# One identity group of sixty products replaced by three of twelve, and the five instruction queues of a gated cross-attention block put in another sequence

**Profiler page.** The page is one execution under the profiler, slowest core; times in us unless marked ns, Lnnn a source line. Parts: engine busy times, 40 slices in busy tenths (PEclk is TensorE's granted clock), DMA queues, the critical chain, the costliest instruction groups (busy, mean ns, idle before and its releaser), DMA issues.

```text
span 163.3 us, 3468 instructions; the slowest of 8 cores (159.5 to 163.3 us)
## 1 busy us (share of the span) xinstructions
PE 136.7 (84%) x1322; PEld 103.0 (63%) x1322; DVE 116.5 (71%) x255; ACT 83.0 (51%) x177; POOL 66.6 (41%) x77
## 2 busy tenths in 40 slices
PE   5808979799997997999769997898299389999992
PEld 5707955475444773786328783564098189999991
DVE  0557989959999968778987479898702865896311
ACT  3007999871595868537868658564000017652000
POOL 2024651310600099339964970412960799100000
PEclk9995799999999999699965999789857959999999
DMA  4899999999732895199000001000020000000110
GB/s 102 194 219 280 398 345 261 285 322 262 205 96 69 285 295 191 22 277 222 24 4 2 0 0 56 4 0 2 4 52 5 0 4 0 6 0 4 54 30 28
DMA packets 5896, 18.82 MB, mean 115 GB/s; under 512 B 1246, under 2 KB 2142, under 8 KB 4856
## 3 DMA queue, kind: packets, MB, share of 16 engines
q1 hardware_dynamic: 5880, 18.61, 39.6%
HBM read 15.06 MB, written 0.46 MB: 95 GB/s over the span
## 4 chain that ended last, share of the span: by engine, by line
PE 48%; DVE 32%; issue 6%; DMA 4%; POOL 4%; ACT 3%; SPq 1%; DVEq 0%; POOLq 0%; ACTq 0%
PE ps_fill L510 24%; DVE row_max L923 6%; PE ps_exp L640 5%; PE ps_pv L659 5%; PE ps_score L612 4%; DMA work<-ctx_in 4%; PE ps_fill L717 4%; PE ps_pv L542 4%; DVE o_norm L943 3%; DVE stats L872 2%; POOL rstd L1034 2%; DVE ctx_t L336 2%; DVE wk_parts L366 2%; DVE k_stage L334 2%; DVE wqo_parts L914 2%
## 5 line engine op out<-in xcount | busy, mean ns | idle before, releaser
L923 DVE TENSOR_REDUCE row_max<-ps_score 112x2 f32<-112x750 f32 x32 | 29.9, 935 | 10.4 <-PE ps_score L612 10.2
L799 ACT ACTIVATE work<-ps_exp 125x448 f32<-125x448 f32 x48 | 24.1, 543 | 16.0 <-PE ps_exp L640 14.0
L366 POOL TENSOR_TENSOR wk_parts<-work 125x224 f32<-125x224 f32 x22 | 16.2, 752 | 31.3 <-ACT work L799 24.1
L510 PE MATMUL ps_fill<-wv_parts,ctx_t 128*125 128x256 f16 x144 | 20.1, 299 | 0.2 <-DVE k_stage L334 0.2
L389 POOL TENSOR_SCALAR w_raw<-w_raw,inverse_scale 128x1024 int32<-128x1024 f32 x16 | 20.1, 1260 | 0.0
L510 PEld LDWEIGHTS ps_fill<-wv_parts,ctx_t 128*125 128x125 f16 x144 | 18.5, 153 | 1.0 <-issue 0.5
L510 PE MATMUL ps_fill<-ctx_t,wk_parts 128*128 128x375 f16 x96 | 17.3, 324 | 1.6 <-DVE wk_parts L914 0.9
L640 PE MATMUL ps_exp<-q_stack,k_stack 100*128 100x224 f16 x96 | 16.1, 282 | 1.1 <-ACT q_stack L789 1.0
L817 ACT ACTIVATE x_normed<-w_raw 128x1024 f32<-128x1024 f32 x16 | 16.8, 1051 | 0.3
L612 PE MATMUL ps_score<-k_stage,q_stage 32*112 32x375 f16 x64 | 12.2, 379 | 3.4 <-DVE row_max L923 3.2
L717 PE MATMUL ps_fill<-x_t,w_ternary 128*128 128x112 f16 x256 | 14.4, 224 | 0.7 <-ACT x_t L823 0.7
(11 more groups left out here) (122 smaller groups left out, 217.8 us busy)
## 6 DMA issues: line engine op xcount, KB each, us to landing
w_raw<-w1t SPq DMA_DIRECT2D x4, 1024.0 KB, 20.7
w_raw<-w2t SPq DMA_DIRECT2D x4, 1024.0 KB, 7.7
k_stack<-k_stage SPq DMA_DIRECT2D x24, 93.8 KB, 4.9
w_raw<-w_k SPq DMA_DIRECT2D x2, 512.0 KB, 11.2
w_raw<-w_q SPq DMA_DIRECT2D x2, 512.0 KB, 13.6
w_raw<-w_v SPq DMA_DIRECT2D x2, 512.0 KB, 17.1
w_raw<-w_o SPq DMA_DIRECT2D x2, 512.0 KB, 24.0
work<-ctx_in SPq DMA_DIRECT2D x3, 224.0 KB, 4.8
```

The costliest lines, as they stand in the source:

```text
L366: on.tensor_tensor(folds[:, i % PROBS, :], probs[:, i % PROBS, 0:NQ], probs[:, i % PROBS, NQ:2 * NQ], ALU.add).then_inc(step_done["fold", ...
L510: done = pe.matmul(out_ap, left(a, c), right(b, c), start=first and n == 0, stop=last and n == total - 1)
L799: on.activation(probs[:, i % PROBS, :], ps_exp[0:KR, i % 3, 0:2 * NQ], ACT.Exp, scale=EXP_SCALE).then_inc(exp_done, 1)
L923: on.tensor_reduce(row_max[:, c, t, s, 2 * pair:2 * pair + 2], ps_score[0:HQ, :, 0:KH], AX.X, ALU.max) \
```

**Timings so far.**

| | before |
| --- | --- |
| median of 3 runs | 166.81 us (166.53 to 167.13) |
| the profiled execution | 165.09 us |
| its span, slowest core | 163.3 us (cores: 159.5 to 163.3) |
| TensorE busy | 136.7 us, 84% |
| VectorE busy | 116.5 us, 71% |
| ScalarE busy | 83.0 us, 51% |
| GpSimd busy | 66.6 us, 41% |
| granted TensorE clock, mean of the slowest core | 0.906 |

**Task.**

```python
q, c = layer_norm(layernorm(x), gq, betq), layer_norm(ctx, gkv, betkv)
Q, K, V = q @ Wq + bq, c @ Wk + bk, c @ Wv + bv           # 16 heads of 32
attn = softmax(Q K^T * 32 ** -0.5)
x = x + tanh(g_xattn) * ((attn @ V) @ Wo + bo)
ternary = lambda W: clip(round(W / (mean(abs(W)) + 1e-5)), -1, 1)
h = relu(layernorm(x) @ ternary(W1).T + b1)               # 2048 wide
out = x + tanh(g_ffn) * (h @ ternary(W2).T + b2)
```

**Change tried.**

`warm.2` with its sixty products is dropped. A new kind of step, `busy`, issues twelve identity products into a bank of `ps_fill`, where nothing reads them: `busy.3` ahead of `cx.6`, `busy.0` between `score.12` and `expo.3`, and `busy.5` between `yt.0` and `f1.0`. The lists of all five queues stand in another sequence, and some steps go to another engine (`fold`, `acc`, `w_hi`, `xx_hi`, and others). Arithmetic, sizes and buffers stay as they are. In the diff the lists of TensorE and VectorE are cut, and that of ScalarE is left out.

```diff
@@ -41,7 +41,8 @@
 EPS = 1e-5
 SPLIT_ROWS = 3 * HD
 STACK_ROWS = SPLIT_ROWS + HC
-WARM_PRODUCTS = (70, 50, 60)
+WARM_PRODUCTS = {0: 70, 1: 50}
+FEW_PRODUCTS = 12
 PIECES = 16
 PIECE = DC * F // 8
 DMA_ROWS = KR // 16 * 16
@@ -55,57 +56,57 @@
 SHIFT = 24.0
 
 SP_STEPS = """
-    ctx.0 cols.0 ctx.1 ctx.2 ctx.3 ctx.4 w.0 x.0 w.1 w.2 gates.0 w.3 w.4 ff.0 ff.1 w.5 ff.2 w.6 w.7 ff.3 ks.0 qs.0
-    rows.0 ff.4 ff.5 ff.6 ff.7 ks.1 bo.0 b2.0 store.0 store.1 store.2 store.3
+    ctx.0 ctx.1 cols.0 ctx.2 ctx.3 ctx.4 w.0 x.0 w.1 w.2 w.3 w.4 gates.0 ff.0 w.5 ff.1 rows.0 ff.2 w.6 ff.3 ks.0 ff.4
+    w.7 qs.0 ff.5 ff.6 ks.1 ff.7 bo.0 b2.0 store.0 store.1 store.2 store.3
 """
 
 PE_STEPS = """
-    warm.0 cx.0 cx.1 cx.2 cx.3 warm.1 cx.4 cx.5 cx.6 k.0 cx.7 k.1 k.2 k.3 xx.0 xx.1 xx.2 k.4 k.5 gate.0 xx.3 k.6 k.7
...
-    score.31 expo.32 pv.6 thr.1 expo.33 expo.34 expo.35 pv.7 mr.3 expo.36 expo.37 expo.38 pv.8 expo.39 expo.40 expo.41
-    op0.0 expo.42 expo.43 op0.1 pv.9 expo.44 expo.45 op0.2 expo.46 expo.47 op1.0 pv.10 pv.11 warm.2 op0.3 op1.1 op1.2
-    op1.3 yt.0 f1.0 f1.1 f1.2 yt.1 f1.3 f1.4 f1.5 f1.6 f1.7 f2.0 f2.1 f2.2 f2.3
+    warm.0 cx.0 cx.1 cx.2 cx.3 warm.1 cx.4 cx.5 busy.3 cx.6 k.0 cx.7 k.1 k.2 k.3 xx.0 xx.1 xx.2 k.4 k.5 gate.0 xx.3
+    k.6 k.7 q.0 q.1 score.0 q.2 score.1 q.3 score.2 k.8 score.3 k.9 k.10 score.4 k.11 score.5 k.12 score.6 k.13
+    score.7 k.14 score.8 k.15 score.9 v.0 mr.0 score.10 v.1 score.11 expo.0 expo.1 expo.2 score.12 busy.0 expo.3
+    expo.4 score.13 expo.5 thr.0 score.14 v.2 score.15 expo.6 expo.7 v.3 score.16 expo.8 expo.9 pv.0 score.17 mr.1
...
+    expo.30 expo.31 score.31 v.11 pv.6 thr.1 expo.32 expo.33 expo.34 mr.3 expo.35 pv.7 op0.0 expo.36 expo.37 expo.38
+    pv.8 expo.39 expo.40 expo.41 expo.42 expo.43 expo.44 pv.9 expo.45 op1.0 op0.1 expo.46 expo.47 pv.10 pv.11 op0.2
+    op0.3 op1.1 op1.2 op1.3 yt.0 busy.5 f1.0 f1.1 f1.2 yt.1 f1.3 f1.4 f1.5 f1.6 f1.7 f2.0 f2.1 f2.2 f2.3
 """
...
 DVE_STEPS = """
...
-    clip.4 fold.47 acc.40 fold.46 clip.5 o_lo.5 take.6 o_lo.6 take.7 op.0 o_lo.7 st2.0 clip.6 refine2.0 norm2.0 op.1
-    clip.7 yt_lo.0 st2.1 clip.8 refine2.1 norm2.1 clip.9 f1_hi.0 yt_lo.1 f1_hi.1 f1_lo.0 f1_lo.1 clip.10 clip.11
-    clip.12 clip.13 f1_hi.2 f1_hi.3 f1_lo.2 clip.14 clip.15 f1_hi.4 f1_lo.3 f1_hi.5 f1_hi.6 f1_lo.4 f1_lo.5 f2.0
-    f1_lo.6 f2.1 f1_hi.7 f1_lo.7 f2.2 f2.3
...
+    o_lo.4 clip.5 acc.43 fold.45 acc.40 o_lo.5 fold.47 fold.46 take.6 o_lo.6 take.7 op.0 st2.0 clip.6 o_lo.7 refine2.0
+    norm2.0 op.1 clip.7 yt_lo.0 st2.1 clip.8 refine2.1 f1_hi.0 norm2.1 clip.9 f1_hi.1 yt_lo.1 clip.10 f1_lo.0 clip.11
+    f1_lo.1 f1_hi.2 clip.12 clip.13 f1_lo.2 clip.14 clip.15 f1_hi.3 f1_hi.4 f1_lo.3 f1_lo.4 f1_hi.5 f1_lo.5 f1_hi.6
+    f2.0 f1_hi.7 f1_lo.6 f2.1 f1_lo.7 f2.2 f2.3
 """
...
 POOL_STEPS = """
-    pow.0 norm.0 pow.1 norm.1 cx_lo.2 pow.2 xx_hi.1 xx_hi.2 xx_lo.3 w_hi.9 w_hi.14 w_hi.12 w_hi.13 w_hi.15 fold.1
-    fold.3 fold.2 round.0 fold.0 fold.4 fold.5 acc.5 round.1 fold.6 acc.4 acc.6 acc.7 acc.9 acc.10 round.2 fold.13
-    round.3 round.4 fold.15 fold.17 acc.16 fold.21 fold.19 round.5 fold.25 fold.23 acc.23 round.6 fold.24 round.7
-    fold.26 fold.29 fold.28 fold.27 fold.37 round.8 fold.38 fold.44 round.9 round.10 xb.0 xb.1 round.11 pow2.0
-    round.12 x2b.0 round.13 pow2.1 round.14 x2b.1 round.15
+    pow.0 norm.0 pow.1 norm.1 cx_lo.2 cx_lo.3 pow.2 xx_hi.1 xx_hi.2 xx_hi.0 w_hi.12 w_hi.15 w_hi.13 fold.1 fold.0
+    w_hi.14 round.0 round.1 fold.3 fold.5 fold.4 acc.4 fold.6 acc.6 fold.7 acc.10 acc.7 fold.9 acc.9 round.2 round.3
+    round.4 fold.16 fold.13 fold.17 round.5 fold.21 fold.19 round.6 fold.23 acc.22 round.7 fold.24 fold.25 fold.28
+    fold.26 fold.29 fold.30 round.8 fold.36 fold.38 fold.44 round.9 round.10 xb.0 xb.1 pow2.0 round.11 x2b.0 round.12
+    pow2.1 round.13 round.14 x2b.1 round.15
 """
 
 
@@ -117,12 +118,12 @@
          "dve": steps_of(DVE_STEPS), "pool": steps_of(POOL_STEPS)}
 
 
-FILL_PARTS = {"q": 1, "k": 2, "v": 2, "mr": 1, "thr": 1, "gate": 1, "f1": 1, "f2": 1}
+FILL_PARTS = {"q": 1, "k": 2, "v": 2, "mr": 1, "thr": 1, "gate": 1, "f1": 1, "f2": 1, "busy": 1}
 FILLS = [(kind, i // FILL_PARTS[kind]) for kind, i in STEPS["pe"]
          if kind in FILL_PARTS and i % FILL_PARTS[kind] == 0]
 FILL_AT = {s: n for n, s in enumerate(FILLS)}
 FILLED = [(kind, i // FILL_PARTS[kind]) for kind, i in STEPS["pe"]
-          if kind in FILL_PARTS and i % FILL_PARTS[kind] == FILL_PARTS[kind] - 1]
+          if kind in FILL_PARTS and kind != "busy" and i % FILL_PARTS[kind] == FILL_PARTS[kind] - 1]
 FILLED_AT = {s: n for n, s in enumerate(FILLED)}
 
 TURNS = [s for s in STEPS["pe"] if s[0] in ("cx", "xx")]
@@ -518,7 +519,7 @@
 
                 unit, part = i // FILL_PARTS[kind], i % FILL_PARTS[kind]
                 at = FILL_AT[kind, unit]
-                if part == 0 and at >= 2:
+                if part == 0 and at >= 2 and FILLS[at - 2][0] != "busy":
 
                     pe.wait_ge(*bank_freed(*FILLS[at - 2]))
                 return ps_fill[:, at % 2, :], unit, part, part == FILL_PARTS[kind] - 1
@@ -536,11 +537,17 @@
 
                     if i == 0:
                         pe.wait_ge(ident16_ready, 1)
-                    if i == 2:
-                        pe.wait_ge(o_taken, 2 * DC)
-                    for _ in range(WARM_PRODUCTS[i]):
-                        pe.matmul(ps_fill[:, 1, 0:P] if i < 2 else ps_pv[:, 0:P], ident16[:, :], ident16[:, :],
+                    if i >= 2:
+
+                        pe.wait_ge(exp_done, H * TH)
+                    for _ in range(WARM_PRODUCTS.get(i, FEW_PRODUCTS)):
+                        pe.matmul(ps_fill[:, 1, 0:P] if i < 2 else ps_exp[:, 2, 0:P], ident16[:, :], ident16[:, :],
                                   start=True, stop=True)
+                elif kind == "busy":
+
+                    bank, _, _, _ = fill(kind, i)
+                    for _ in range(FEW_PRODUCTS):
+                        pe.matmul(bank[:, 0:P], ident16[:, :], ident16[:, :], start=True, stop=True)
                 elif kind == "cx":
 
                     s, c = i // DC, i % DC
```

More of the change, by code:

```diff
@@ L64 @@
[L64 to L68, removed]
@@ L69 @@
-    expo.24 score.28 expo.25 v.8 v.9 expo.26 expo.27 score.29 pv.5 expo.28 expo.29 score.30 v.10 v.11 expo.30 expo.31
-    score.31 expo.32 pv.6 thr.1 expo.33 expo.34 expo.35 pv.7 mr.3 expo.36 expo.37 expo.38 pv.8 expo.39 expo.40 expo.41
-    op0.0 expo.42 expo.43 op0.1 pv.9 expo.44 expo.45 op0.2 expo.46 expo.47 op1.0 pv.10 pv.11 warm.2 op0.3 op1.1 op1.2
-    op1.3 yt.0 f1.0 f1.1 f1.2 yt.1 f1.3 f1.4 f1.5 f1.6 f1.7 f2.0 f2.1 f2.2 f2.3
+    warm.0 cx.0 cx.1 cx.2 cx.3 warm.1 cx.4 cx.5 busy.3 cx.6 k.0 cx.7 k.1 k.2 k.3 xx.0 xx.1 xx.2 k.4 k.5 gate.0 xx.3
@@ new lines @@
+    k.6 k.7 q.0 q.1 score.0 q.2 score.1 q.3 score.2 k.8 score.3 k.9 k.10 score.4 k.11 score.5 k.12 score.6 k.13
+    score.7 k.14 score.8 k.15 score.9 v.0 mr.0 score.10 v.1 score.11 expo.0 expo.1 expo.2 score.12 busy.0 expo.3
+    expo.4 score.13 expo.5 thr.0 score.14 v.2 score.15 expo.6 expo.7 v.3 score.16 expo.8 expo.9 pv.0 score.17 mr.1
+    expo.10 pv.1 score.18 expo.11 expo.12 expo.13 score.19 v.4 score.20 v.5 score.21 expo.14 v.6 expo.15 score.22 pv.2
+    score.23 expo.16 v.7 expo.17 score.24 expo.18 pv.3 score.25 expo.19 expo.20 expo.21 score.26 expo.22 pv.4 mr.2
@@ L73 @@
+    expo.23 score.27 v.8 score.28 expo.24 v.9 expo.25 score.29 expo.26 expo.27 expo.28 expo.29 score.30 pv.5 v.10
+    expo.30 expo.31 score.31 v.11 pv.6 thr.1 expo.32 expo.33 expo.34 mr.3 expo.35 pv.7 op0.0 expo.36 expo.37 expo.38
+    pv.8 expo.39 expo.40 expo.41 expo.42 expo.43 expo.44 pv.9 expo.45 op1.0 op0.1 expo.46 expo.47 pv.10 pv.11 op0.2
+    op0.3 op1.1 op1.2 op1.3 yt.0 busy.5 f1.0 f1.1 f1.2 yt.1 f1.3 f1.4 f1.5 f1.6 f1.7 f2.0 f2.1 f2.2 f2.3
 """
 ACT_STEPS = """
-    norm.0 cx.0 cx.1 w_hi.0 cx.2 cx_hi.1 cx.3 norm.1 cx_hi.3 w_hi.1 cx_hi.0 cx_hi.2 w_hi.2 cx.4 w_hi.3 cx.5 cx.6
@@ L77 @@
[L77 to L81, removed]
@@ L82 @@
-    o.2 expo.31 expo.32 expo.33 expo.34 expo.35 v.5 o.3 mr.3 expo.36 expo.37 expo.38 expo.39 expo.40 expo.41 expo.42
-    expo.43 o.4 expo.44 expo.45 expo.46 expo.47 o.5 o.6 o.7 yt.0 f1.0 f1.1 f1.2 yt.1 f1.3 f1.4 f1.5 f1.6 f1.7
+    norm.0 cx.0 cx.1 cx_hi.1 cx.2 w_hi.0 cx.3 cx_hi.0 w_hi.1 norm.1 cx_hi.3 cx_hi.2 cx.4 w_hi.3 cx.5 w_hi.2 cx.6 cx.7
+    cx_hi.4 w_hi.4 w_hi.5 norm.2 k_hi.0 norm.3 cx_hi.6 k_hi.1 xx.0 xx.1 w_hi.7 xx.2 k_hi.2 xx.3 sum.0 sum.1 tanh.0
+    k_hi.3 w_hi.9 q_hi.1 w_hi.8 q_hi.2 sum.2 q_hi.3 w_hi.11 k_hi.4 k_hi.5 sum.3 sum.4 k_hi.6 sum.5 k_hi.7 sum.6 sum.7
@@ new lines @@
+    mr.0 sum.8 v.0 expo.0 expo.1 expo.2 expo.3 expo.4 expo.5 expo.6 v.1 expo.7 expo.8 mr.1 expo.9 expo.10 expo.11
+    expo.12 expo.13 v.2 sum.9 expo.14 expo.15 sum.10 expo.16 sum.11 o.0 expo.17 sum.12 expo.18 expo.19 expo.20 expo.21
+    expo.22 v.3 mr.2 expo.23 sum.13 sum.14 expo.24 expo.25 expo.26 expo.27 o.1 expo.28 v.4 expo.29 expo.30 sum.15
```

(17 more changed lines are left out.)

**After the run.** The kernel now needs 5.8% less time.

| | before | after |
| --- | --- | --- |
| median of four executions | 166.67 us | 156.9 us (156.16 to 157.97) |
| ratio, 95% interval | | 0.9422 (0.9327 to 0.9518) |
| the profiled execution | 165.09 us | 156.46 us |
| span of the slowest core | 163.3 us | 154.7 us |
| spans of the eight cores | 159.5 to 163.3 us | 151.2 to 154.7 us |

The kernel became faster by 9.8 us in the medians and by 8.6 us in the profiled executions. That lies outside the predicted range of 159.0 to 165.0 us, and is nearly twice the 5.0 us forecast.

A forecast was written before the change was run, and what follows sets the result against it. It took the kernel as bound by a serial stretch between attention and feed-forward part, with sixty useless products in the chain. Terms -6.7 - 0.2 + 0.9 + 0.5 + 0.5 = -5.0 us gave 161.8 us, range 159.0 to 165.0.

The forecast's parts named there:

- the direction: Whole kernel: chances given were faster 0.88, same 0.04, slower 0.08.
- the main term: Between last output normalisation and residual add: removing the sixty identity products starts the residual add 6.7 us earlier.
- 0.2 us for moving a split behind the statistics: Ahead of the output projection: moving o_lo.7 behind the statistics gives 0.2 us more.
- GpSimd's first bias add: At the residual add: it waits only for the last normalisation (118.7) and this add, half done near 118.8.
- the new sequences of the five queues ahead of 115 us I put at zero: Ahead of 115 us: reordering the queues changes nothing, with two to three microseconds on either side.
- charged 0.5 us together: Groups of twelve ahead of cx.6 and expo.3: they cost 0.5 us together, as part falls into waits.
- The charge of 0.9 us for a longer stretch at half clock in the feed-forward part: Start of the feed-forward part: with less work ahead, the low clock may last longer, costing 0.9 us.
- The last twelve, just ahead of the feed-forward part, were charged 0.5 us: Behind yt.0: twelve products cost 1.2 us at half clock against a wait of 0.7, so 0.5 more.
- +1.9 of charges: Costs given back: 0.9 for half clock in the feed-forward part, 0.5 behind yt.0, 0.5 for the other two groups.

**Why the prediction was wrong: the direction and the main term held, the middle and the clock did not.**

**The main cause** of the gain is that sixty identity products left the chain between the last output normalisation and the residual add. The prediction said so and put it at 6.7 us, plus 0.2 us for moving a split behind the statistics. In the median core that wait shrank from 6.7 to 0.4 us, so by 6.3 us. Two runs isolate it: with only the sixty taken out of the kernel before, the span fell from 162.2 to 156.2 us; with only the sixty put back into the kernel after, it rose from 153.8 to 159.9 us. About 6 of the 8.4 us of the median core are this one edit. As a size, the 6.7 was 0.4 too large for the median core, and near the 6.6 us by which the wait shrank on the slowest one, from which it was read. The prediction was also right that the residual add would then wait for GpSimd's first bias add, which ended 0.1 us ahead of it.

**The step that failed** is "the new sequences of the five queues ahead of 115 us I put at zero". The last normalisation came 2.2 us earlier in the median core (115.6 instead of 117.8). Core by core, the way from the fourth to the last normalisation took 22.2 us before, and 20.0 us in seven of the eight cores after. On that way every core of the kernel before spent 3.4 us at half clock, from 100 to 104 us on, behind a stretch in which TensorE mostly waited for the shifts that VectorE makes of the row maxima and for ScalarE's copy of them (busy for 0.62 of 2 us on the slowest core). No core of the kernel after fell to half clock there.

Two runs take this apart. Twelve identity products put into that gap of the kernel before, the sixty already gone and the sequences as they were, kept the clock at 1.00 and shortened the same way from 22.2 to 20.7 us. A second twelve in that run, at 82 us, left the half clock there as it was. So 1.5 us is the price of the half clock at 102 us. And the kernel after with all three groups of twelve taken out still had no half clock there, and 20.0 us in four of six undisturbed cores: it is the new sequences that avoid it, and not the groups. Other cores show a like price for a stretch a little earlier: in the kernel after and its variants the way took 20.0 us in 27 undisturbed cores, and 21.5 or 21.6 in the seven that fell to half clock just ahead of or at the fourth normalisation, between 90 and 98 us. Whether the sequences avoid the stretch by shorter waits or by other positions of the work, and what the remaining 0.7 us of this way are, stays open. So does the rest of the 2.2 us: the fourth normalisation came 0.6 us earlier in the median, within a scatter of some 3 us in both kernels.

**The two groups of twelve ahead of the last normalisation were charged 0.5 us together, and that had the wrong sign.** With the one between the first scores and the exponentials (`score.12` and `expo.3`) taken out of the kernel after, the median span is 1.0 us longer (154.8 against 153.8) and half clock returns between 56 and 64 us in all eight cores. The group among the transposes of the context (ahead of `cx.6`) made no difference that these runs show: without it as well, four undisturbed cores came to 154.7 us.

**The charge of 0.9 us for a longer stretch at half clock in the feed-forward part failed too.** From its first product to the start of the second layer it took 14.7 us before and 14.5 after. The stretch lasted 3.4 us in all eight cores, where two of the eight had 6.9 before. On the slowest core it began 1.8 us ahead of the first of these products, over the transposes and the twelve identity products, and no longer 0.2 us ahead. So less of it fell on the first 96: 5.67 us instead of 6.37. Why it began sooner there was not tested. The sixty had not paid for themselves by a clock restored to full either: they ran at half clock themselves for most of their length, and the products after the next wait met half clock again.

**The last twelve, just ahead of the feed-forward part, were charged 0.5 us** beyond the wait that they partly fill. Their direct cost is 0.4 us at most. Where half clock covered them and the transposes ahead of them, the way from the residual add to the first feed-forward product took 6.4 us, and 6.0 with all groups taken out; at full clock it took 5.6 us with them and without. With them as the only group, the way through the first feed-forward layer took 14.6 us, and without any group 15.4, on four and six cores. Whether they return more than they cost by the clock is so not settled.

The measured terms add up as -0.6 - 1.5 - 6.3 + 0.3 - 0.2 - 0.1 = -8.4 us. The forecast of -5.0 us had -6.9 for the wait and the moved split, +1.9 of charges, and nothing for the front. The runs show -6.3 for the wait, next to nothing for all that stands behind it, and -2.2 for the front. The medians of the times, 9.8 us apart, moved somewhat more than the median cores; that remainder is not explained, and 8.4 us lies inside the interval of the ratio (8.0 to 11.2 us).

The lesson in reading is in the slices of the clock. The line of the kernel before showed four places below full speed ahead of the last normalisation, one of them in the first 20 us. The prediction read the clock only where it knew of a change, and so took every term at half clock as something to lose and none as something to win.

**What to carry to other kernels.**

Products that only keep TensorE busy belong where it would wait anyway. Twelve in a wait of 1.0 us gained 1.5 us here, and twelve just ahead of waits of 0.2 to 0.6 us gained about 1 us; twelve in another wait of 1.1 us gained nothing, so each place has to be tried. Sixty in the chain cost about 6 us, ran at half clock for most of their length, and did not spare the next stage from it. When the order of work changes ahead of a stage, list each stretch at half clock with the wait that precedes it and what depends on it, and give the forecast a term for each that may vanish, with its own range, instead of zero.

**What the runs showed of the hardware that was not expected.**

The clock fell here behind short waits. On core 3 of the kernel before it fell at about 103.7 us, and the waits in the 8 us before it were 0.7 and 1.0 us long, with work between them. Twelve products in the longer held it at 1.00, in all eight cores. The same twelve at 82 us, where the wait had been 1.1 us, did not. The Trainium skill, "TensorE: Matmul & The Clock Gate", section "Part 1: The HAM clock gate", says that "the default state is throttled, and activity releases the throttle". The traces agree: behind a wait of 3.4 us, the sixty products of the kernel before ran at 0.50 for some 5 us before the clock rose, with TensorE busy all the while (5.27 us in the first row of its windows). The 0.97 of the second row is a mean that still holds the last 0.2 us at half clock.

```profile
118.00:124.00 6.00, 5.27 (x50) 5.27 (x51) 0.64 (x2) 0.39 (x1) 3.15 (x3) 0.50 0.16 38
124.00:128.00 4.00, 3.45 (x25) 2.11 (x22) 2.39 (x6) 0.00 (x0) 0.43 (x1) 0.97 0.00 0
```
